# A perceiver of twelve blocks on one core: the normalisation between two blocks taken tile by tile, L1's second normalisation by algebra

**Profile.** One profiled execution on the slowest core, in us unless ns is written; L12 is line 12 of the kernel. 1 busy time (PEld: TensorE's weight loads), 2 busy tenths in 40 slices (PEclk: granted clock), 3 DMA queues, 4 the chain that ended last, 5 costly groups with the idle time before them and its releaser, 6 DMA issues.

```text
span 3198.1 us, 45867 instructions
## 1 busy us (share of the span) xinstructions
PE 2570.3 (80%) x18381; PEld 1873.0 (59%) x18381; DVE 1807.3 (57%) x4234; ACT 1015.9 (32%) x2357; POOL 531.6 (17%) x523
## 2 busy tenths in 40 slices
PE   6899898899998887776459959999925888886793
PEld 3666556444587786453358848888612677754542
DVE  5555434666312787448611146676575777759747
ACT  2333211233210332113311125555210566624344
POOL 3222200000121001102010033333101333311000
PEclk8999899899999887887569989999965999997786
DMA  3000000222211330000176621111002111100000
GB/s 119 24 24 26 30 1 1 104 69 70 79 47 38 102 112 8 0 2 0 42 294 254 233 85 53 51 49 51 13 0 100 46 61 61 53 30 3 3 1 13
DMA packets 46964, 188.15 MB, mean 59 GB/s; under 512 B 6400, under 2 KB 20512, under 8 KB 42144
## 3 DMA queue, kind: packets, MB, share of 16 engines
q1 hardware_dynamic: 45216, 181.03, 16.5%
q0 software_dynamic: 1536, 4.20, 0.4%
HBM read 174.94 MB, written 9.18 MB: 58 GB/s over the span
## 4 chain that ended last, share of the span: by engine, by line
PE 66%; DVE 20%; ACT 7%; issue 5%; POOL 2%; DMA 1%; DVEq 0%; ACTq 0%; POOLq 0%
PE bank L510 53%; PE bank L2811 2%; PE bank L582 2%; PE bank L520 1%; ACT weights L2840 1%; DVE stats L550 1%; PE bank L900 1%; PE bank L1951 1%; DVE L_xattn_scratch L1901 1%; DVE L_xattn_scratch L1899 1%; PE bank L1215 1%; PE bank L3840 1%; DVE L_xattn_parts L3198 1%; ACT L_xattn_scratch L949 1%; DVE L_attn_scratch L2375 1%
## 5 line engine op out<-in xcount | busy, mean ns | idle before, releaser
L510 PE MATMUL bank<-L_xattn_parts 128*128 128x258 f32 (+1 forms) x2304 | 413.8, 334 | 29.9 <-DVE L_xattn_parts L3198 13.6
L510 PEld LDWEIGHTS bank<-L_xattn_parts 128*128 128x128 f32 x2304 | 342.9, 192 | 84.8 <-issue 44.4
L2938 POOL TENSOR_SCALAR weights<-weights,L_xattn_scratch 128x257 f32<-128x257 f32 x256 | 234.9, 937 | 480.7 <-DVE L_xattn_scratch L2881 480.7
L510 PE MATMUL bank<-L_ffn_scratch,weights 128*128 128x512 f32 (+2 forms) x548 | 234.2, 587 | 0.0
L510 PE MATMUL bank<-L_ffn_scratch 128*128 128x128 f32 (+4 forms) x1396 | 211.2, 305 | 11.3 <-DVE L_ffn_scratch L3433 10.7
L510 PEld LDWEIGHTS bank<-L_ffn_scratch 128*128 128x128 f32 (+3 forms) x1396 | 176.7, 183 | 39.2 <-issue 17.3
L510 PE MATMUL bank<-weights,L_xattn_scratch 128*128 128x512 f32 (+2 forms) x420 | 173.3, 559 | 13.9 <-DVE L_xattn_scratch L1101 10.7
L2840 ACT ACTIVATE weights<-bank,L_xattn_scratch 128x257 f32<-128x257 f32 x256 | 118.5, 474 | 194.8 <-DVE L_xattn_scratch L2876 194.8
L510 PEld LDWEIGHTS bank<-L_ffn_scratch,weights 128*128 128x128 f32 (+1 forms) x548 | 104.2, 200 | 129.6 <-issue 129.2
L510 PE MATMUL bank<-L_xattn_scratch 128*128 128x64 f32 (+3 forms) x928 | 158.3, 326 | 24.6 <-ACT L_xattn_scratch L955 17.0
L510 PE MATMUL bank<-L_ffn_more_parts,L_ffn_parts 128*128 128x512 f32 x768 | 175.8, 391 | 0.0
(11 more groups left out here) (499 smaller groups left out, 4908.4 us busy)
## 6 DMA issues: line engine op xcount, KB each, us to landing
L_ffn_scratch<-in_s_Wgu SPq DMA_DIRECT2D x23, 2144.0 KB, 8.6
L_xattn_scratch<-in_ctx SPq DMA_DIRECT2D x54, 579.0 KB, 3.7
weights<-in_s_eW SPq DMA_DIRECT2D x32, 512.0 KB, 3.7
L_xattn_scratch<-in_ctx_twice SPq DMA_DIRECT2D x22, 579.0 KB, 3.8
XN<-in_s_eW SPq DMA_DIRECT2D x32, 256.0 KB, 2.8
L_xattn_scratch<-in_ctx SPq DMA_DIRECT2D x32, 193.0 KB, 2.4
weights<-in_ctx_twice SPq DMA_DIRECT2D x10, 579.0 KB, 3.6
weights<-in_ctx SPq DMA_DIRECT2D x10, 579.0 KB, 3.7
```

Of the source, the lines that this page charges most:

```text
L510: done = pe.e.matmul(out, lhsT=l, rhs=r, start=first and i == 0, stop=stop and i == n - 1)
L2938: g.e.tensor_scalar(p, p, total, None, ALU.mult).then_inc(*g.did("weights_divided"))
```

**Timings so far.**

| what | value |
|---|---|
| time, median of 3 | 3201.07 us (3195.02 to 3201.88) |
| the profiled execution's own time | 3199.39 us |
| its span in the profile | 3198.1 us, 45867 instructions |
| mean granted clock of TensorE | 0.876 |
| PE busy | 2570.3 us (80%) |
| DVE busy | 1807.3 us (57%) |
| ACT busy | 1015.9 us (32%) |
| POOL busy | 531.6 us (17%) |
| chain that ended last | PE 66%, DVE 20%, ACT 7%, issue 5%, POOL 2%, DMA 1% |
| DVE statistics, line 550 | 8 tiles at a time, 128 calls, 407 to 429 ns each |
| POOL power, line 567 | 32 calls, median 1038 ns |

**Reference program.**

```python
def _layernorm(x, axis=-1, eps=1e-05):
    m = jnp.mean(x, axis=axis, keepdims=True)
    v = jnp.var(x, axis=axis, keepdims=True)
    return (x - m) / jnp.sqrt(v + eps)
...
x = x + _L0_xattn_ref(ctx_768, _layernorm(x, axis=-1), ...)
x = x + _L0_attn_ref(_layernorm(x, axis=-1), ...)
x = x + _L0_ffn_ref(_layernorm(x, axis=-1), ...)
x = x + _L1_xattn_ref(_layernorm(x, axis=-1), ctx_768, ...)
...
x = x + _L3_ffn_ref(_layernorm(x, axis=-1), ...)
```

```python
x = layernorm(x_text, g_norm_in, b_norm_in)
scale_in, shift_in = jnp.split(c_t @ W_film_in + b_film_in, 2, axis=-1)
x = x * (1.0 + mod_gate * scale_in) + mod_gate * shift_in
y = s4d(x, log_dt, A_re, A_im, C_re, C_im, D_skip)
scale_out, shift_out = jnp.split(c_t @ W_film_out + b_film_out, 2, axis=-1)
y = y * (1.0 + mod_gate * scale_out) + mod_gate * shift_out
xt = x_text + y
h = layernorm(xt, g_ffn, b_ffn)
h = jax.nn.gelu(h @ W1 + b1, approximate=False) @ W2 + b2
xt = xt + h
return layernorm(xt, g_norm_out, b_norm_out)
```

**Patch.** Behind each block's sum into a tile of X, DVE takes that tile's statistics at once (`leave_tile_dve`), and POOL raises three groups of tiles (0 to 3, 4 to 6, 7) to the power. Where "early" holds and XN is free, the normals of tiles 0 to 3 are written behind tile 5's sum; all others follow tile 7's statistics. The start of the next block waits only for what stood ahead of the last tile's statistics (`leave`), and its transposes wait for each tile's normal. "Early" is off behind the cross-attentions of L0, L2 and L3 and behind L1's attention. In L1's first block, the variance of the normal form is had from that of X (`rstd2`), so that the inner normal is written straight from X; the film projections go ahead of its transposes; and the two later normalisations run by groups of tiles, the last with the added row summed into X earlier by POOL and without a separate pass of DVE. The calls of `normalise_dve` and `normalise_pool` at the heads of the blocks go away, but for L0's first block and the one inside L2's attention. Lines that repeat one pattern in other blocks are left out.

```diff
+    def leave(self):
+
+        self.left = self.latest
...
     def ends(self):
-        return [q.latest for q in (self.pe, self.dve, self.act, self.pool)]
+        return [q.left or q.latest for q in (self.pe, self.dve, self.act, self.pool)]
 
     def meet(self):
 
         now = self.ends()
         for q in (self.pe, self.dve, self.act, self.pool, self.sp):
             q.wait_ge(*now)
+            q.left = None
...
+GROUPS = (range(0, 4), range(4, 7), range(7, 8))
+
+
+def of_group(tiles):
+    return slice(tiles[0], tiles[-1] + 1)
+
+
+def statistics_dve(c, x, t):
+
+    v = c.dve
+    v.wait_ge(v.last())
+    v.e.bn_stats(c.stats[:, t, :], x[:, t, :]).then_inc(*v.did("dve_step"))
+    for tiles in GROUPS:
+        if t == tiles[-1]:
+            stats = v.last()
+            for i in tiles:
+                v.wait_ge(stats)
+                v.e.bn_aggr(c.meanvar[:, i, :], c.stats[:, i, :]).then_inc(*v.did("dve_step"))
+            v.wait_ge(v.last())
+            v.e.tensor_scalar(c.rstd[:, of_group(tiles)], c.meanvar[:, of_group(tiles), 1], LN_EPS, None, ALU.add
+                              ).then_inc(*v.did("variance"))
+
+
+def group_rstd_pool(c, i, tiles):
+
+    c.pool.wait_ge(c.at("variance", i))
+    c.pool.e.tensor_tensor(c.rstd[:, of_group(tiles)], c.rstd[:, of_group(tiles)], c.const("mhalf")[:, :len(tiles)], ALU.pow
+                           ).then_inc(*c.pool.did("rstd"))
+
+
+def group_normal_dve(c, x, i, tiles):
+    v = c.dve
+    v.wait_ge(c.at("rstd", i))
+    for t in tiles:
+        v.e.tensor_scalar(c.XN[:, t, :], x[:, t, :], c.meanvar[:, t, 0:1], c.rstd[:, t:t + 1], ALU.subtract, ALU.mult
+                          ).then_inc(*v.did("normal"))
+
+
+def leave_tile_dve(c, t, free=(), early=True):
+
+
+    v = c.dve
+    if t == TILES - 1:
+        v.leave()
+    first = c.variances = c.variances if t else c.count("variance")
+    statistics_dve(c, c.X, t)
+    if t == TILES - 1 or early and t == 5:
+        v.wait_ge(*free)
+    if early and t == 5:
+        group_normal_dve(c, c.X, first, GROUPS[0])
+    if t == TILES - 1:
+        for g in range(1 if early else 0, len(GROUPS)):
+            group_normal_dve(c, c.X, first + g, GROUPS[g])
+        n = c.count("normal")
+        c.normals = [c.at("normal", n - TILES + i) for i in range(TILES)]
+
+
+def leave_pool(c):
+    c.pool.leave()
+    for g, tiles in enumerate(GROUPS):
+        group_rstd_pool(c, c.variances + g, tiles)
...
         v.wait_ge(at("output", t))
         v.e.tensor_tensor(c.X[:, t, :], B[6][:, :D], c.X[:, t, :], ALU.add).then_inc(*v.did("added"))
+        leave_tile_dve(c, t, early=False)
...
     l0_attn_dve(c, m)
-    normalise_pool(c)
+    leave_pool(c)
...
 def l0_attn_pe(c, m):
     pe, at, B = c.pe, c.at, c.banks
-    turn_pe(c, c.XN, lambda t: at("normal", t))
+    turn_pe(c, c.XN, lambda t: c.normals[t])
...
     def output(t):
         v.wait_ge(at("output", t))
         v.e.tensor_tensor(c.X[:, t, :], B[4][:, :D], c.X[:, t, :], ALU.add).then_inc(*v.did("added"))
+        leave_tile_dve(c, t, [at("turned", 3)])
...
                 v.e.scalar_tensor_tensor(out=c.X[:, t], in0=B[t][:, i * D:(i + 1) * D], scalar=m.gate_tok[:, e:e + 1],
                                          in1=c.X[:, t], op0=ALU.mult, op1=ALU.add).then_inc(*v.did("experts_added"))
+            if p == L0F_E // 2 - 1:
+                leave_tile_dve(c, t, [at("low_pieces", L0F_PIECES - 1)])
...
     v, at, B = c.dve, c.at, c.banks
-    normalise_dve(c, c.X, c.XN)
+    v.e.tensor_scalar(m.rstd2, c.meanvar[:, :, 1], 1.0 + LN_EPS, LN_EPS ** 2, ALU.mult, ALU.add).then_inc(*v.did("variance"))
...
-    normalise_pool(c)
+    g.wait_ge(c.at("variance", 0))
+    g.e.tensor_tensor(m.rstd2, m.rstd2, c.const("mhalf")[:, :TILES], ALU.pow).then_inc(*g.did("rstd"))
...
 def l1_film_pe(c, m):
     pe, at, B = c.pe, c.at, c.banks
-    turn_pe(c, m.tok, lambda t: at("normal", TILES + t))
-
     def film(w, bank, free):
         project_pe(c, c.wc(w, DC), m.ct3, 2 * DC, [], lambda n: (bank + n) % 8, free)
 
-    film("fi", 4, lambda n: at("features_scaled", n - 4) if n >= 4 else None)
+    film("fi", 4, lambda n: None)
+    turn_pe(c, m.tok, lambda t: at("normal", t), banks=(4, 5, 6, 7), free=lambda n: at("biased", n))
     pe.wait_ge(at("modulated", 0))
     for n in range(4):
         k, h = divmod(n, DC)
...
     film("fo", 0, lambda n: None)
     pe.wait_ge(at("biased", 15))
     tokens_pe(c, m.y3, lambda k: at("modulated", 1), lambda n: n, lambda n: None)
-    turn_pe(c, c.XN, lambda t: at("normal", 2 * TILES + t), banks=(4, 5, 6, 7))
+    turn_pe(c, c.XN, lambda t: at("normal", TILES + t), banks=(4, 5, 6, 7))
...
-    for n in (1, 3):
-        a.wait_ge(c.at("turned_back", n))
-        a.e.activation(m.tok[:, 2 * n:2 * n + 2], B[n], ACT.Copy).then_inc(*a.did("act_tokens"))
+    for n in range(4):
+        h, k = divmod(n, DC)
+        a.wait_ge(c.at("turned", 8 + n))
+        a.e.activation(c.XT[:, k, h * HALF:(h + 1) * HALF], B[4 + n], ACT.Identity, scale=c.w("gf")[:, k:k + 1],
+                       bias=c.w("bf")[:, k:k + 1]).then_inc(*a.did("features"))
...
 def l1_film_dve(c, m):
     v, at, B = c.dve, c.at, c.banks
-    normalise_dve(c, c.XN, m.tok, call=1)
-    turn_dve(c, m.x3, c.w("gi"), c.w("bi"), call=1)
+    v.wait_ge(at("rstd", 0))
+    for t in range(TILES):
+        v.e.tensor_scalar(m.tok[:, t], c.X[:, t], c.meanvar[:, t, 0:1], m.rstd2[:, t:t + 1], ALU.subtract, ALU.mult
+                          ).then_inc(*v.did("normal"))
 
     def modulate(x, bias, call):
         first = 2 + 8 * call
         project_bias_dve(c, m.film, 2 * DC, bias, lambda n: (4 * (1 - call) + n) % 8, first=first)
+        if call == 0:
+            turn_dve(c, x, c.w("gi"), c.w("bi"), call=1, banks=(4, 5, 6, 7))
         scale, shift = m.flat(m.film[:, :DC]), m.flat(m.film[:, DC:])
         v.wait_ge(v.last())
         v.e.tensor_scalar(scale, scale, c.w("mg"), 1.0, ALU.mult, ALU.add).then_inc(*v.did("dve_step"))
...
         v.wait_ge(at("late_taps", n), v.last())
         v.e.tensor_tensor(dst, dst, m.seqs(B[4 + n])[:, :, L1X_TAPS:], ALU.add).then_inc(*v.did("taps_added"))
     modulate(m.y3, c.w("bfo"), 1)
-    for n in (0, 2):
+    for n in range(TILES // 2):
+        both = slice(2 * n, 2 * n + 2)
         v.wait_ge(at("turned_back", n))
-        v.e.tensor_copy(m.tok[:, 2 * n:2 * n + 2], B[n]).then_inc(*v.did("dve_tokens"))
-    v.wait_ge(v.last(), at("act_tokens", 1))
-    for t in range(TILES):
-        v.e.tensor_tensor(m.tok[:, t], m.tok[:, t], c.XN[:, t], ALU.add).then_inc(*v.did("tokens_added"))
-    normalise_dve(c, m.tok, c.XN, call=2, ready=lambda t: at("tokens_added", t))
-    turn_dve(c, c.XT, c.w("gf"), c.w("bf"), call=2, banks=(4, 5, 6, 7))
+        v.e.tensor_tensor(m.tok[:, both], B[n].rearrange("p (t d) -> p t d", t=2), c.XN[:, both], ALU.add
+                          ).then_inc(*v.did("tokens_added"))
+        for t in (2 * n, 2 * n + 1):
+            statistics_dve(c, m.tok, t)
+        if n == 2:
+            group_normal_dve(c, m.tok, 1, GROUPS[0])
+    for i in (1, 2):
+        group_normal_dve(c, m.tok, 1 + i, GROUPS[i])
...
 def l1_film_pool(c, m):
     g = c.pool
-    normalise_pool(c, call=1)
     shift = m.flat(m.film[:, DC:])
     for call in range(2):
         g.wait_ge(c.at("biased", 8 * call + 7))
         g.e.tensor_scalar(shift, shift, c.w("mg"), None, ALU.mult).then_inc(*g.did("shifts"))
-    normalise_pool(c, call=2)
+        if not call:
+            g.wait_ge(c.at("normal", TILES - 1))
+            for t in range(TILES):
+                g.e.tensor_tensor(c.X[:, t], c.X[:, t], c.w("bo"), ALU.add).then_inc(*g.did("shift_added"))
+    for i, tiles in enumerate(GROUPS):
+        group_rstd_pool(c, 1 + i, tiles)
...
 def l1_mlp_dve(c, m):
+
     v, at, B = c.dve, c.at, c.banks
-    for t in range(TILES):
+    first = c.count("variance")
+
+    def add(t):
         v.wait_ge(at("mlp_output", t))
         v.e.tensor_tensor(m.tok[:, t], B[t][:, :D], m.tok[:, t], ALU.add).then_inc(*v.did("mlp_added"))
-    normalise_dve(c, m.tok, c.XN, call=3, ready=lambda t: at("mlp_added", t))
-    for t in range(TILES):
-        v.wait_ge(at("normal", 3 * TILES + t))
-        v.e.tensor_tensor(c.XN[:, t], c.XN[:, t], c.w("go"), ALU.mult).then_inc(*v.did("dve_step"))
-        v.wait_ge(v.last())
-        v.e.tensor_tensor(c.XN[:, t], c.XN[:, t], c.w("bo"), ALU.add).then_inc(*v.did("dve_step"))
-        v.wait_ge(v.last())
-        v.e.tensor_tensor(c.X[:, t], c.X[:, t], c.XN[:, t], ALU.add).then_inc(*v.did("added"))
+        statistics_dve(c, m.tok, t)
+
+    def normalise(i):
+        group_normal_dve(c, m.tok, first + 2 * i, GROUPS[i])
+        v.wait_ge(v.last(), at("shift_added", TILES - 1))
+        for t in GROUPS[i]:
+            v.e.tensor_tensor(c.XN[:, t], c.XN[:, t], c.w("go"), ALU.mult).then_inc(*v.did("dve_step"))
+        scaled = v.last()
+        for t in GROUPS[i]:
+            v.wait_ge(scaled)
```

(41 more changed lines are left out.)

38 lines of the change are left out of this document (14 added, 24 removed).

**Forecast.** TensorE was taken to idle behind serial VectorE normalisation at block boundaries and L1's end. Gains of 13, 15.5, 1 and 18.5 made 48 us; less 8 given back, 40 us: 3161 us, range 3143 to 3182.

**Effect.** Run time stayed within half a per cent, down by 0.47%.

The changed kernel takes 3186.31 us (3181.82 to 3187.98), where the kernel before takes 3201.07 us: a ratio of 0.9953, with a 95% interval of 0.9939 to 0.9968. It is about 15 us faster where 40 were forecast, and lies above the range of 3143 to 3182 us.

The account below looks back on a forecast made before the run.

Parts of the forecast that it names:

- the 8 us to be given back: Loops of the cross-attentions and L1's attention: tile statistics, plus later loads and clears where sums lag, cost 8 us.
- the boundaries' 29.5: Block boundaries outside L1's first block: 13 us without early normals, 15.5 with them, 1 behind L2's feed forward.
- L1's 18.5: L1's first block: 5.03 us at the film, about 3 behind it and about 10.5 at the block's end.
- the four without early normals: Four boundaries where only the last tile's statistics and one normal stay behind the last sum: 3.2 us each, 13 together.
- With early normals: Boundaries where TensorE goes on right after the last sum: 4, 4, 6 and 1.5 us won, 15.5 together.
- L0's feed forward gains nothing: Behind L0's feed forward, sums already run back to back for 8.76 us; statistics among them only move work: 0.
- The end: End of L1's feed forward: of 21.53 us idle TensorE about 10.5 go; last tile's statistics, powers and gains remain.
- Behind the film: L1's first block, the wait of 7.73 us behind the film: loses about 3 us.
- The film: Inside L1's first block: it no longer waits 5.03 us, as its normalisation is had by algebra.
- statistics cost 0.5 us a tile: Loops of the cross-attentions and L1's attention: statistics of eight tiles, about 0.5 us each, part of 8 us given back.
- Early normals behind L1's experts: Boundary behind L1's experts: TensorE goes on right after the last sum, about 4 us won.
- The way that was named to end slower: Whole kernel: fewer pauses lower the granted clock from 0.876 to 0.855, giving about 3220 us; chance of slower 0.03.

**Why the prediction was wrong.**

The forecast was 40 us less: 29.5 won at the ten boundaries outside L1's first block, 18.5 inside that block, and 8 given back where the tile statistics now stand in the blocks' loops. The measured gain is 15. The main cause of the measured outcome is L1's first block: with only its part of the change the kernel took 3183.25 us, with the whole change 3186.31, and before 3201.07.

The step that failed is the 8 us to be given back, a term that counted only VectorE's added work. In the profiles the ten other boundaries won 24.4 us of TensorE's pauses at their heads and gave 25.4 back inside the blocks, as together these blocks became 1.0 us longer. Of these, 6.4 are VectorE's delay in the loops of L2's and L3's cross-attentions, near the size that was forecast; 15.4 are matmuls at 1.2 GHz in the loops of L0's attention and L3's cross-attention, a cost that stood at nothing in the forecast's sum; 3.6 were not traced to a place. Two other terms were too large by about 5 us each: the boundaries' 29.5, and L1's 18.5.

- That TensorE stands idle behind a serial piece of VectorE at the boundaries was right. Its pauses at the ten heads outside L1's first block, summed from the rows of the transposes, shrank as follows. At the four without early normals, where 3.2 each was forecast: 3.1 us behind L0's cross-attention (4.90 to 1.79), 3.1 and 3.1 behind L2's and L3's, 1.9 behind L1's attention. With early normals: 4.3 behind L0's attention (4.90 to 0.56, forecast 4), 1.4 behind L1's experts (forecast 4), 6.6 behind L2's attention (7.58 to 1.02, forecast 6, where the second sum moved in among the tiles), 1.5 behind L3's attention (forecast 1.5). Behind L2's feed forward, where 1 was forecast, the pause grew by 0.7 (12.80 to 12.40 and 1.10). The last tile's statistics took 0.43 us, where 0.35 was reckoned.
- That L0's feed forward gains nothing, as its sums run back to back, was right: the pause was 8.48 and is 8.41 us.
- In L1 18.5 us were forecast and the traces show 13.3 for the whole block. The end held: the pause went from 21.53 to 11.11 us, where 10.5 less was forecast. Behind the film it went from 7.73 to 4.77 us in two parts, where 3 less was forecast. The film brought 3.2 of its 5.03 us, from the end of the work ahead of it to the matmuls behind it: that wait is down to 0.56, but the film's projections, which now go first, took 16.25 us instead of 14.08 at a granted clock of 0.86 instead of 0.99, and the wait for VectorE that follows grew from 10.21 to 11.26 us. That makes some 16.6 us; what took the rest back was not traced, and other profiles of the same code show 10.2 to 17.6 us for the block.
- That statistics cost 0.5 us a tile in the loops of the cross-attentions was right as a size for VectorE (0.43 us of work, 0.45 us a tile on the path), but what follows from it was left out. L2's loop grew by 3.6 us, without a fall of the clock. L3's grew by 8.4: 2.8 from six pauses of TensorE that went from 1.45 to about 1.9 us, 5.6 from matmuls at 1.2 GHz, as fourteen that took 5.08 us instead of 3.54. Two of the four falls came behind pauses that had grown and two behind others. With these two boundaries as before, L2's and L3's loops took 339.8 and 320.8 us, as before the change, and the kernel 3177.85 us. Each loop so lost more than the 3.1 us that its boundary had won.
- Not foreseen at all: the loop of L0's attention grew from 120.2 to 129.9 us although TensorE's instructions and pauses in it are the same. Behind each pause of 2.57 us TensorE ran at 1.2 GHz for a while, in every round after the change and in only some before; a round with such matmuls is said to fall. With the pause filled by matmuls that nobody reads, the loop took 115.3 us and the kernel 3166.68. The statistics in that loop are not needed for it: without them every round still fell. Entered 1.7 us later, the second round kept 3.72 us and from the fourth on every round fell; entered 3.4 us later, every round fell.
- Early normals behind L1's experts were to save 4 us. They waited 2.95 us for a power that stood behind sixteen gathers in GpSimd's queue, and the next block's context was loaded that much later: its first matmuls came 18.1 us behind the last gather's issue, where the kernel before had 16.6. Written late, the last sum came 3.0 us sooner behind the last gather's issue, and these matmuls after 15.0 us.
- The way that was named to end slower, a lower clock through fewer pauses, has its direction half right: TensorE's busy time grew by 20.8 us for the same matmuls, with a mean clock of 0.872 instead of 0.876. But in the loops above the clock fell behind pauses that stayed or had grown, and with the pauses of L0's attention filled it fell there once instead of in each round.

The Trainium skill, "TensorE: Matmul & The Clock Gate", section "HAM oscillation — how this bites in real kernels", tells of loops in which each pass waits and the array then starts each pass at half its clock. The trace agrees: six rounds of L0's attention, each with its sixteen matmuls in 6.6 us instead of 3.7. In the Trainium skill's example the waits are 3 to 5 us; here pauses of 2.57 us were enough. The same page of the Trainium skill, in the section "What's actually happening", says that the count of slow matmuls of one kernel varies from run to run. Here too: the kernel with the boundary ahead of L0's attention put back comes to this loop by the code of the kernel before, and its profiled execution fell in every round, while the kernel before and the one with L1's part alone took 5.2 us for the first round's matmuls and 3.72 for two more.

Left open: what makes the loop of L0's attention fall in every round or in some, and so whether the change or the chance of an execution cost its 9.8 us. Each kernel has one profile. Of three that come to the loop by the code of the kernel before, one fell in every round; of four that come to it by the changed code without delay, all did. Neither the statistics in the loop nor the boundary ahead of it is needed for it.

**What to carry to other kernels.**

Count a removed wait only together with the pauses that stay: where TensorE pauses once in each round of a loop, pauses of 2.57 us cost up to 2.9 us more in matmuls at 1.2 GHz behind them, and a loop with more matmuls, put into these pauses, was 14.7 us faster. Work that is moved from a boundary into a loop is free only if its engine isn't the one that the loop waits for; look up that loop's waits before moving it. A short operation put behind a queue of sixteen issued gathers waits for all of them, and whatever starts the next block's loads should stand ahead of it.

**What the runs showed of the hardware.**

- Pauses of 2.57 us were followed by 3.72, 5.41 or 6.47 us for the same sixteen matmuls of TensorE, in one loop of one execution of the kernel before. Pauses of 1.45 us in L3's loop were followed by 3.50 to 3.54 us for its fourteen matmuls; of six of 1.89 to 2.02 us after the change two were followed by 5.08 and 4.44, four by 3.5.
- Filling the pauses of L0's attention with 2.31 us of matmuls in each round brought that loop's granted clock from 0.83 to 0.99 and shortened it by 14.7 us.
- At the end of L1's experts the power of 128x4 values took GpSimd 1.06 us and that of 128x1 values still 0.65 us, while VectorE's statistics of 128x256 took 0.43 us.
